# Building an attention's last pair of stacks in steps 7 and 8, and issuing the exchanges behind the shifts

**Profiler page.** How to read it: one execution, slowest core, us unless ns; L and a number is a source line. 1 busy time by engine, 2 the same in 40 slices (tenths; PEclk the granted TensorE clock), 3 DMA queues, 4 the chain that set the end, 5 groups by cost and what they waited for, 6 DMA issues and landing times. The chain is left out here.

```text
span 380.5 us, 7238 instructions; the slowest of 8 cores (376.4 to 380.5 us)
## 1 busy us (share of the span) xinstructions
PE 343.2 (90%) x2936; PEld 157.9 (42%) x2936; DVE 299.4 (79%) x551; ACT 206.2 (54%) x255; POOL 44.2 (12%) x80
## 2 busy tenths in 40 slices
PE   6999899999989798799999999999988799998993
PEld 2456433333333343365554333333323233335692
DVE  3578899999993457777678999999931599998882
ACT  2344677677768423602444777778776359650420
POOL 6970000000000000063000000000000400000000
PEclk9999999999999999989999999999999699999998
DMA  7199000000001010000592000000000899960001
GB/s 182 38 220 223 1 3 3 1 3 3 2 3 50 0 43 2 1 2 1 143 239 62 3 1 3 3 0 3 3 3 2 81 123 124 124 45 1 2 5 43
DMA packets 42825, 17.05 MB, mean 45 GB/s; under 512 B 38344, under 2 KB 40040, under 8 KB 42792
## 3 DMA queue, kind: packets, MB, share of 16 engines
q1 hardware_dynamic: 42456, 16.32, 26.7%
q10 hardware_dynamic: 336, 0.27, 0.2%
HBM read 6.96 MB, written 0.68 MB: 20 GB/s over the span
## 5 line engine op out<-in xcount | busy, mean ns | idle before, releaser
L482 DVE TENSOR_REDUCE l_maxima<-l_banks 128x1 f32<-128x512 f32 x256 | 161.9, 679 | 12.2 <-PE l_banks L315 10.6
L457 ACT ACTIVATE l_probs<-l_scores 128x1024 f32<-128x1024 f32 x128 | 127.3, 1027 | 43.0 <-PE l_scores L339 43.0
L351 PE MATMUL l_banks<-l_probs,v_ext_sb 128*32 128x256 f32 x1024 | 81.4, 391 | 0.6 <-ACT l_weighed L451 0.3
L339 PE MATMUL l_scores<-q_swapped_sb,k_swapped_sb 64*128 64x512 f32 x138 | 54.1, 454 | 2.9 <-DMA q_swapped_sb<-l_shift 1.6
L315 PE MATMUL l_banks<-k_stack_sb,q_stack_sb 64*128 64x512 f32 x128 | 50.4, 456 | 0.7 <-DVE k_stack_sb L476 0.7
L315 PE MATMUL l_banks<-k_swapped_sb,q_swapped_sb 64*128 64x512 f32 x128 | 50.0, 455 | 0.2
L339 PE MATMUL l_scores<-q_stack_sb,k_stack_sb 64*128 64x512 f32 x118 | 47.4, 458 | 2.4 <-ACT l_probs L457 1.5
L351 PEld LDWEIGHTS l_banks<-l_probs,v_ext_sb 128*32 128x32 f32 x1024 | 20.4, 108 | 42.3 <-ACT l_probs L457 24.0
L339 PEld LDWEIGHTS l_scores<-q_swapped_sb,k_swapped_sb 64*128 64x128 f32 x138 | 21.7, 184 | 29.2 <-issue 20.9
L339 PEld LDWEIGHTS l_scores<-q_stack_sb,k_stack_sb 64*128 64x128 f32 x118 | 18.6, 184 | 30.3 <-issue 15.7
L569 POOL TENSOR_TENSOR two_heads_sb<-l_turned,l_inv 128x96 f32<-128x96 f32 x16 | 5.6, 348 | 213.7 <-DVE l_inv L515 213.7
(11 more groups left out here) (269 smaller groups left out, 453.0 us busy)
## 6 DMA issues: line engine op xcount, KB each, us to landing
toeplitz_sb<-taps_rows SPq DMA_DIRECT2D x4, 1152.0 KB, 21.4
q_swapped_sb<-q_stack_sb SPq DMA_DIRECT2D x16, 256.0 KB, 5.3
k_swapped_sb<-k_stack_sb SPq DMA_DIRECT2D x16, 256.0 KB, 5.8
w_conv_sb<-conv SPq DMA_DIRECT2D x1, 432.0 KB, 6.8
x_quads_sb<-xhat_sb SPq DMA_DIRECT2D x4, 96.0 KB
out<-x_sb SPq DMA_DIRECT2D x2, 192.0 KB, 2.2
w_sb<-w SPq DMA_DIRECT2D x2, 144.0 KB, 5.5
proj_sb<-proj SPq DMA_DIRECT2D x16, 18.0 KB
```

The source lines that it names most:

```text
L339: ins = pe.matmul(scores[u % 2][:, i, :], rows(1, h)[:, c * P:(c + 1) * P], rows(0, h)[:, half(i)], start=True, stop=True)
L351: ins = pe.matmul(pv[32 * j:32 * j + 32, 0:QUARTER], v_ext[:, c, h, :], probs[:, u % PROBS, j * QUARTER:(j + 1) * QUARTER], start=(c == 0) ...
L457: act.activation(probs[:, u % PROBS, :], scores[u % 2][:].rearrange("p i n -> p (i n)"), ACT.Exp).then_inc(S["exp_done"], 1)
L482: ins = dve.tensor_reduce(maxima[:, h % 2, c, i:i + 1], ring[r % RING][:], AX.X, ALU.max)
```

**Timings so far.**

| what | value |
|---|---|
| time, median of 3 runs | 383.01 us (382.55 to 384.28) |
| the profiled execution's own time | 382.32 us |
| its span on the slowest core, core 5 | 380.5 us |
| spans of the eight cores | 376.4 to 380.5 us |
| TensorE, VectorE, ScalarE busy | 90%, 79%, 54% of the span |
| mean granted TensorE clock of core 5 | 0.984 |
| DMA traffic from 30 to 37 us, first lead-in | mostly 200 to 280 GB/s |
| one exchange DMA from issue to landing, those issued after 30 us | 7.6 to 7.8 us |
| TensorE's second scores waiting for shift rows, whole span | 2.5 us in 4 waits, the longest 0.8 us |

**Computes.**

```python
x = x + _L0_conv_ref(_gn(x), ...)   # attention
x = x + _L1_conv_ref(_gn(x), ...)   # attention, k and v from sampled positions
x = x + _L2_conv_ref(_gn(x), ...)   # RWKV and a 3x3 convolution
x = x + _L3_conv_ref(_gn(x), ...)   # depthwise 13x13, 3x3 and 1x1

# both attentions, for each image:
attn = jnp.einsum('bhnd,bhmd->bhnm', q, k) * scale
attn = jax.nn.softmax(attn, axis=-1)
out = jnp.einsum('bhnm,bhmd->bhnd', attn, v)
out = ... @ w_proj + b_proj
```

**Modification.** The builds of pairs 1 to 3 now stand in steps 0 to 3, 7 and 8, and v in step 4; six zero matmuls each go into steps 5, 6, 9, 10 and 11. The first build of pair 3 waits until ScalarE has taken v out of the PSUM bank that both use, and the first unit waits for pair 3's q stack in place of v. ScalarE's program takes v out between the stacks of pairs 2 and 3. SyncE issues pair 0's exchange first, and the exchange of pair h + 1 behind the shift of head h. What is computed is the same.

```diff
--- before.py
+++ after.py
@@ -186,6 +186,8 @@
 WARM_XHAT, WARM_PARTS = 3, 3
 WARM_FIRST = 6
 BOTH_FROM = 5
+BUILD_STEPS = (0, 1, 2, 3, 7, 8)
+V_STEP = 4
 
 
 def scores_of_step(k):
@@ -326,7 +328,7 @@
                 h, c = divmod(u, CHUNKS)
                 if i == 0:
                     if u == 0:
-                        pe.wait_ge(S["v_out"], 1)
+                        pe.wait_ge(stack_out[0], outs(PAIRS - 1))
                     elif u == 1:
                         pe.wait_ge(stack_out[1], outs(PAIRS - 1))
                     else:
@@ -390,19 +392,21 @@
                         tile_half(k, i)
                     if i == 0 and turn_of_step(k) is not None:
                         turn(k, turn_of_step(k))
-                    if 2 * (PAIRS - 1) < k <= LEAD and i == HALVES - 1:
+                    if V_STEP < k <= LEAD and k not in BUILD_STEPS and i == HALVES - 1:
                         keep_clock_beside(pe, warm, pv, WARM_FIRST, first=True)
-                if k < 2 * (PAIRS - 1):
-
-                    pair, t = divmod(k, 2)
+                if k in BUILD_STEPS:
+
+                    pair, t = divmod(BUILD_STEPS.index(k), 2)
                     pair += 1
                     if pair_ready is not None:
                         pe.wait_ge(*pair_ready(pair))
                     pe.wait_ge(stack_out[t], outs(pair - 1))
+                    if k > V_STEP and t == 0:
+                        pe.wait_ge(S["v_out"], 1)
                     for i in range(HALVES):
                         build(t, pair, i)
-                if k == 2 * (PAIRS - 1):
-                    pe.wait_ge(stack_out[0], outs(PAIRS - 1))
+                if k == V_STEP:
+                    pe.wait_ge(stack_out[0], outs(PAIRS - 2))
                     for c in range(CHUNKS):
                         ins = pe.matmul(scores[0][:, c // CHUNKS_HALF, c % CHUNKS_HALF * P:c % CHUNKS_HALF * P + C],
                                         v_source[:, c * P:(c + 1) * P], v_weights, start=True, stop=True)
@@ -429,11 +433,15 @@
             for i in range(HALVES):
                 act.wait_ge(built[0], i + 1)
                 act.activation(stacks[0][:, 0, half(i)], scores[0][:, i, :], ACT.Copy).then_inc(stack_out[0], 1)
-            for pair in range(1, PAIRS):
+            def stack(pair):
+
                 for t in range(2):
                     act.wait_ge(built[t], HALVES * (pair + 1))
                     act.activation(stacks[t][:, pair, :], scores[t][:].rearrange("p i n -> p (i n)"), ACT.Copy
                                    ).then_inc(stack_out[t], 1)
+
+            for pair in range(1, PAIRS - 1):
+                stack(pair)
             act.wait_ge(S["v_done"], 1)
             for i in range(HALVES):
                 ins = act.activation(
@@ -441,6 +449,7 @@
                     scores[0][:, i, :].rearrange("p (c n) -> p c n", n=P)[:, :, 0:C].rearrange("p c (h d) -> p c h d", d=HEAD_DIM),
                     ACT.Copy)
             ins.then_inc(S["v_out"], 1)
+            stack(PAIRS - 1)
 
             do("scalar before the exponentials", act)
 
@@ -573,12 +582,16 @@
 
         def sync(sp):
             do("sync first", sp)
-            for pair in range(PAIRS):
+
+            def exchange(pair):
+
                 for t in range(2):
                     sp.wait_ge(stack_out[t], outs(pair))
                     for to, of in ((0, HEAD_ROWS), (HEAD_ROWS, 0)):
                         sp.dma_start(swapped[t][to:to + HEAD_ROWS, pair, :].bitcast(F32),
                                      stacks[t][of:of + HEAD_ROWS, pair, :].bitcast(F32)).then_inc(swap_in[pair], DMA_INC)
+
+            exchange(0)
             for k in range(STEPS):
                 if turn_of_step(k) is None:
                     continue
@@ -588,6 +601,8 @@
                 sp.dma_start(high_rows(0, h)[PRODUCT_ROWS:ALL_ROWS].bitcast(F32), shift[h % 2][:].bitcast(F32)).then_inc(shift_in[h % 2], DMA_INC)
                 if shifts_of(h) == 2:
                     sp.dma_start(low_rows(0, h)[PRODUCT_ROWS:ALL_ROWS].bitcast(F32), shift[h % 2][:].bitcast(F32)).then_inc(shift_in[h % 2], DMA_INC)
+                if h + 1 < PAIRS:
+                    exchange(h + 1)
             do("sync", sp)
 
         return {"tensor": tensor, "scalar": scalar, "vector": vector, "gpsimd": gpsimd, "sync": sync}, [
```

**Outcome.** Faster: a run takes 0.96% less time than it did.

The changed kernel took 379.06 us, median of 6 runs, beside 382.64 us for the kernel before in the same rounds; the ratio is 0.9904 with a 95% interval of 0.9879 to 0.9929, so 2.7 to 4.6 us less. The forecast was 381.2 us, the range 380.1 to 382.6.

What follows compares the result with a forecast made beforehand. The prediction took VectorE's score reductions to pace the lead-in and bound what follows without gaps. Its terms summed as 383.0 - 1.7 (wait) - 0.1 (rearrangement) = 381.2 us, range 380.1 to 382.6.

Steps and rivals of the forecast that it cites:

- the wait: First unit of real scores (step 11), both attentions: VectorE's idle behind the late shift goes, returning 0.90 + 0.83 = 1.7 us.
- the rearrangement: Lead-in steps: two build groups (1.20 us) trade places with v and zero matmuls (0.83 us), gaining 0 to 0.2 us per attention.
- the one idle time that the change can remove: Lead-in: of VectorE's waits for late score halves, only the last, 0.90 us at step 11 in the first attention, is removable.
- The late exchanges: After the first shift: later exchanges leave eight or more steps before their first reader, so they should cost nothing.
- The forecast's fear: Later shifts land about 0.3 us late behind exchanges; fourteen waits cost 4 us, about 385 us; slower by over 0.5%: 0.06.

**Why the prediction was right about the cause and wrong about the size.**

**The main cause of the gain was the one forecast.** In the kernel before, the DMA that writes head 0's shift rows was issued while the last of 4 MB of stack exchanges was still draining from the same queue, and TensorE reached the first unit of second scores before it had landed. The DMA packets show it on every core and in both attentions: another 0.46 to 0.62 MB of exchanges passed between the issue of the shift and its first packet, which came 1.9 to 2.65 us after the issue. With SyncE's new order alone, and the builds left where they were, nothing passed ahead of it, it came after 1.35 to 1.41 us, and TensorE's wait was gone on every core: the lead-in of an attention fell from 22.05 and 22.18 us in the mean to 21.05 and 21.11, which is 2.07 of the 2.65 us that the whole change takes off the two lead-ins. With only the last pair's exchange put behind the shift it fell to 21.08, the same. What counts is data in flight when the shift is issued.

The Trainium skill, in "DMA: Bandwidth & Descriptors", section "Queues, rings and completion order", says that each DMA engine takes the descriptors of one ring in their order. The traces agree: with exchanges ahead in its queue the shift took 3.64 us from issue to its reader on core 5, and a later head's shift 2.55 us at most on an empty queue.

**The step that failed was the size of two terms of the sum.** The forecast took 1.7 us for the wait and 0.1 us for the rearrangement from 383.0 and gave 381.2; the measured 379.06 lies 2.14 us lower. Of these the wait is 0.37 and the rearrangement 0.48. Another 0.36 is the start of the sum: 383.0 was the median of three runs, and that of six was 382.64. The last 0.93 is the slowest core's gain of 3.58 us beyond the 2.65 of the lead-ins.

**The wait was read from one core.** It was put at 0.90 + 0.83 = 1.7 us, VectorE's gaps on the slowest core of one execution, and it measured 2.07 us of lead-in. The gaps were read rightly there, but on the eight cores they were 1.35 to 2.75 us for the first two shifts, 2.1 in the mean. Core 5 was the slowest in part for other reasons: its first k stack was copied at 17.64 us where six of the other seven cores had it between 14.47 and 15.83, and its stage between the attentions took 52.53 us where six took 50.94 to 50.99. It was no guide to the wait on the others.

**The rearrangement was priced by TensorE's time alone.** The forecast held the wait for the shift to be the one idle time that the change can remove, and it was not. The rearrangement was put at 0 to 0.2 us an attention, from how long builds and zero matmuls hold TensorE, and entered as 0.1 in all; it measured 0.25 and 0.33, together 0.58. In the kernel before, builds left VectorE gaps of 0.49 and 0.27 us before steps 5 and 6, and v one of 1.09 before step 7, 1.85 together. With v in step 4 there is one gap of 1.33 us in place of the three. Of the two late builds, that in step 7 leaves no visible gap, and that in step 8 widens one from 0.28 to 0.52 us. The sum is 0.52 - 0.24 = 0.28 us an attention on the two cores read; what moving v would bring was no term of the forecast.

**The late exchanges cost nothing, as forecast.** The forecast's fear was that each later shift would land 0.3 us late behind them. The loops took 90.26 to 90.36 us with them and 90.28 to 90.42 without, so this is in no core's loop.

**The range was too narrow at its lower end.** From the median of six the terms as measured give 382.6 - 2.65 = 380.0 us, just below the 380.1 of the range. The first comparison gave 379.06 and the repeated one 379.34, while the mean span of all cores fell by 2.57 us in the repeated one. The time is that of the slowest of eight cores whose spans differ by several us, and its median fell by 0.9 us more than the lead-ins did in the first comparison, and by 0.3 more in the second. No stage was found that gives the 0.9: most of it is probably luck, which core of which run was slowest, but this is argued and not shown.

**One part would have been a loss alone.** With the builds late and the old order kept, the kernel took 392.55 us in its one run: the shift then stood in SyncE's program behind an exchange whose stack was not yet built, and TensorE waited 3.20 us for it in the first attention.

**What stays open.** In the kernel before, the even cores waited longer than the odd ones (2.5 to 2.6 us beside 1.2 to 1.6). They had more left ahead of the shift because they drained more slowly: the packets of the 4 MB took 19.2 to 19.3 us on the even cores and 18.7 to 18.8 on the odd ones, and in the profiled executions of two other kernels, late builds with the old order and pair 3's exchange alone behind the shift, the even cores were the slower ones again (12.5 us for the first 2.9 MB beside 12.2 to 12.3). Why they drain more slowly was not tried, and the spans do not show it: over 17 runs those of even and odd cores are 378.22 and 378.11 us in the mean. With the new order alone the mean span fell by 1.57 us (378.17 to 376.60) where its lead-ins gave 2.07; five of its eight cores in the profile spent 52.6 to 53.7 us between the attentions, two of eight before (52.5 and 53.6), and three and two of eight in the two profiles of the whole change. Whether the earlier start makes that likelier or it was chance is open.

**What to carry to other kernels.**

A small DMA that the next step waits for is best not issued while bulk transfers drain from its queue: issue only what is needed first, then the small one, then the bulk whose reader is far off, and move producers later only together with that order. Before pricing a wait, read it on all cores and not on the slowest alone. An idle gap goes at the price of the gap, and gaps of neighbouring steps do not simply add: here one long hold took the place of three shorter ones.

**What the runs showed that was not expected.**

A wait of 3.20 us on TensorE cost more than 3.20 us. In the kernel with late builds and the old order, lead-in and loop of an attention were together 4.7 and 4.9 us longer in the mean of the cores than with the whole change. After the wait, on the slowest core, the granted clock was 0.50, which is 1.2 of 2.4 GHz, from 42 to 46 us, and VectorE idled 1.26 and 0.72 us more; the waits of 0.55 to 1.47 us in the kernel before were followed by loops of the usual 90.3 us. The Trainium skill, in "TensorE: Matmul & The Clock Gate", section "Part 1: The HAM clock gate (the "warmup" mystery)", says that the throttled clock is the default and activity releases it; the trace agrees, with the 0.50 coming behind the wait and 0.88 behind a stretch in which TensorE was busy throughout.

The stage between the attentions has two or three lengths, with no change to it. With the new order alone it took 50.97 us on core 5 and 53.70 on core 4. Busy time of core 4 in three stretches of that stage (us; busy time and count of TensorE's matmuls, its weight loads, VectorE, ScalarE and GpSimd; granted clock, DMA share, GB/s):

```profile
155.00:161.00 6.00, 4.99 (x31) 2.42 (x31) 4.31 (x8) 3.27 (x7) 1.99 (x2) 0.96 0.00 0
161.00:167.00 6.00, 6.00 (x30) 3.78 (x26) 3.28 (x6) 0.00 (x0) 2.87 (x3) 0.50 0.00 0
167.00:173.00 6.00, 6.00 (x52) 4.03 (x51) 4.42 (x8) 0.59 (x1) 4.26 (x3) 0.97 0.01 3
```

The clock is at half for some 6 us on that core; core 0 of the same execution keeps 1.00 in the same stretches and takes 51.01 us. In all six profiled executions the cores that took 50.9 to 51.0 us there show no such dip, and every core that took 52.1 to 53.7 us shows one. What sets it off is not shown: TensorE's wait of 1.01 us ahead of it stands on cores with the dip and on cores without. Such a dip, on some cores and not on others, is as large as the whole effect that was studied.
